# Two attention items to a step, TensorE's step in four stretches of one tile shape, lag of one step, scores masked from PSUM

## The edit

Two items (eight heads, `g0` and `g0 + 1` of one chunk) form a pair, so that there are 16 pairs where there were 32 items. In slot s, TensorE runs, with fills between: the scores of pair s (tiles of 32 rows); the carried-state products of pair s and the turned queries of pair s-1 (128 x 128 tiles), beside the fills; the weights of pair s-1 (tiles of 64 rows); and then P and D and the state update of pair s and the C state and output of pair s-1 (tiles of 32 columns). The carried C state is now added up by VectorE in SBUF, no longer in PSUM, and its products are cut from 64 into 32 columns. Scores and weights share one PSUM tile of two banks. The copy of the scores by ScalarE is gone: VectorE masks them twice out of PSUM. The masks, the P and D tiles and the weights have one buffer of double size in place of two. ScalarE, VectorE and GpSimd take the same work in instructions of twice the width, and tables give each fill its slot and its turn in it.

The diff, cut to its core (removed lines are mostly left out; they are the functions printed above):

```diff
+NPAIR = U * NG // 2 * NCU
+PER_U = NPAIR // U
+PAIR_UPDATES = NG // 2 * (NC - 1)
+FIRST_SLOT, BRANCH_SLOT, END_SLOT = -2, 7, 30
+
+FILL_AT = {("xt", 0): (-2, 0.2), ("left", 0): (-2, 0.6), ("kv", 0): (-2, 0.7),
+           ("left", 1): (-1, 0.3), ("kv", 1): (-1, 0.4), ("left", 2): (-1, 0.5),
+           ("kv", 2): (0, 0.1), ("left", 3): (0, 0.2), ("kv", 3): (0, 0.6),
+           ("wo", 0): (5, 0.0), ("xt2", 0): (7, 0.0),
+           ("gu", 0): (7, 0.6), ("gu", 1): (7, 0.7), ("gu", 2): (7, 0.8), ("gu", 3): (7, 0.9),
+           ("h1", 0): (8, 0.8), ("h1", 1): (8, 0.9), ("h2", 0): (9, 0.8), ("h2", 1): (10, 0.1), ("w3", 0): (10, 0.9)}
+FIRST_AT = {("xt", 0): (-1, 0.0), ("left", 0): (-1, 0.1), ("right", 0): (-1, 0.2), ("left", 1): (-1, 0.3),
+            ("right", 1): (-1, 0.4), ("kv", 0): (-1, 0.5), ("kv", 1): (-1, 0.6),
+            ("left", 2): (0, 0.1), ("right", 2): (0, 0.2), ("left", 3): (0, 0.3), ("right", 3): (0, 0.4),
+            ("kv", 2): (0, 0.6), ("kv", 3): (0, 0.7)}
+BESIDE_AT = {("h1", 0): (10, 0.5), ("h1", 1): (11, 0.5), ("h2", 0): (12, 0.5), ("h2", 1): (14, 0.5), ("w3", 0): (16, 0.5)}
+LAST_AT = {("xt2", 0): (8, 0.0), ("gu", 0): (9, 0.0), ("gu", 1): (9, 0.1), ("gu", 2): (10, 0.0), ("gu", 3): (10, 0.1),
+           ("h1", 0): (11, 0.0), ("h1", 1): (12, 0.0), ("h2", 0): (14, 0.0), ("h2", 1): (15, 0.0), ("w3", 0): (16, 0.0)}
+NORM_AT = {"ln1": -3, "ln2a": 5, "ln2b": 6, "ln3": 10}
+BESIDE_NORM = {"ln3": 19}
+LAST_NORM = {"ln2a": 6, "ln2b": 7, "ln3": 17}
+FIRST_NORM = {"ln1": -2}
...
+F_BANKS = 2
+X_BANK, T_BANK, OE_BANK, SK_BANK = 2, 3, 4, 5
+FIRST_BANKS = {("left", 0): 1, ("right", 0): X_BANK, ("left", 1): T_BANK, ("right", 1): OE_BANK, ("kv", 0): 0, ("kv", 1): 1,
+               ("left", 2): 0, ("right", 2): T_BANK, ("left", 3): 1, ("right", 3): OE_BANK}
...
+def pair_at(s):
+
+    if not 0 <= s < NPAIR:
         return None
...
-        score = sb("score", [P, 2, 2, P])
-        pm, dm, wt = sb("pm", [P, 2, 4, P]), sb("dm", [P, 2, 4, P]), sb("wt", [P, 2, 4, P])
+        kn, vn = sb("kn", [P, 2, NCU, NG, P]), sb("vn", [P, 2, NCU, NG, P])
+        kk = sb("kk", [P, 2, 8, 2, DK])
+        pm, dm, wt = sb("pm", [P, 8, P]), sb("dm", [P, 8, P]), sb("wt", [P, 8, P])
         skbd = sb("skbd", [P, NG, 2, 2, 2 * DK])
         ebd = sb("ebd", [P, NG, 2, 2, DK])
-        qpn = sb("qpn", [P, 2, 2, P])
+        qpn = sb("qpn", [P, 4, P])
         ot = sb("ot", [P, 2, NG, TU])
         silu = sb("silu", [P, 2, TU])
         pre = sb("pre", [P, 4, TU])
...
-        a_v, w_v = aw_v[:, 0], aw_v[:, 1]
-        x_v = ps_x[:, 0:2 * P].rearrange("p (r t) -> p r t", r=2)
-        t_v = ps_o[:, P:3 * P].rearrange("p (r t) -> p r t", r=2)
+        ps_x, ps_t = bank("ps_x"), bank("ps_t")
+        ps_oe, ps_sk = bank("ps_oe"), bank("ps_sk")
+        ps_f = [bank("ps_f0"), bank("ps_f1"), ps_x, ps_t, ps_oe, ps_sk]
+        aw_v = ps_aw[:].rearrange("p k (y t) -> p y k t", y=4)
+        x_v = ps_x[:].rearrange("p (y t) -> p y t", y=4)
+        t_v = ps_t[:].rearrange("p (y t) -> p y t", y=4)
+        o_v = ps_oe[:, 0:2 * P].rearrange("p (i t) -> p i t", i=2)
+        e_v = ps_oe[:, 2 * P:2 * P + 4 * DK].rearrange("p (y f) -> p y f", y=4)
         sk_v = ps_sk[:].rearrange("p (g r f) -> p g r f", g=NG, r=2)
-        e_v = ps_e[:, 0:NG * 2 * DK].rearrange("p (g r f) -> p g r f", g=NG, r=2)
         f_v = [b[:, 0:TU].rearrange("p (c d) -> p c d", c=NCU) for b in ps_f]
         f_2 = [b[:].rearrange("p (n t) -> p n t", n=2) for b in ps_f]
 
...
+            def scores(s, u, j, g0, c, cu):
 
                 b = u % 2
                 if cu == 0:
...
+                    pe.wait_ge(s_leftc, NG * u + g0 + 2)
+                    pe.wait_ge(s_rightc, NG * u + g0 + 2)
+                for y in range(4):
+                    g, r = g0 + y // 2, y % 2
+                    for hh in range(2):
+                        q = 64 * hh + DK
+                        m = mm(aw_v[:, y, hh, :], left[q:q + DK, b, g, r, cols(cu)], right[q:q + DK, b, g, r, cols(cu)],
+                               start=True, stop=True)
                 m.then_inc(s_a, 1)
 
...
+            def carried(s, u, j, g0, c, cu):
+
+                pe.wait_ge(s_skbd, update_number(s - 2) + 1)
+                pe.wait_ge(s_p, s)
+                pe.wait_ge(s_d, s)
+                for y in range(4):
+                    g, r = g0 + y // 2, y % 2
+                    mm(x_v[:, y, :], skbd[:, g, r].rearrange("p a b -> p (a b)"), right[:, u % 2, g, r, cols(cu)],
+                       start=(y == 0), stop=False, skip_group_check=True)
+
+            def turn_qp(s, u, j, g0, c, cu):
+
+                k = update_number(s)
+                pe.wait_ge(s_p, s + 1)
+                if s == 0:
+                    wait_read(0, "right", 2)
+                if k >= 1:
+                    pe.wait_ge(s_qpn, k)
+                for y in range(4):
+                    g, r = g0 + y // 2, y % 2
+                    m = nc.tensor.transpose(t_v[:, y, :], left[:, u % 2, g, r, cols(cu)], ident)
+                m.then_inc(s_t, 1)
+
+            def weights(s, u, j, g0, c, cu):
+
+                pe.wait_ge(s_p, s + 1)
+                pe.wait_ge(s_d, s + 1)
+                if s + 1 < NPAIR:
+                    pe.wait_ge(s_m, s + 2)
+                for y in range(4):
+                    g, r = g0 + y // 2, y % 2
+                    for hh in range(2):
+                        q = 64 * hh
+                        m = mm(aw_v[:, y, hh, :], left[q:q + 64, u % 2, g, r, cols(cu)], right[q:q + 64, u % 2, g, r, cols(cu)],
+                               start=True, stop=True)
+                m.then_inc(s_w, 1)
+
+            def pd(s, u, j, g0, c, cu):
+
                 if cu == 0:
...
+                    pe.wait_ge(s_kn, NG * u + g0 + 2)
+                pe.wait_ge(s_m, s + 1)
+                if s == 0:
+                    wait_read(0, "right", 0)
+                elif c == 0:
+                    pe.wait_ge(s_p, s)
+                    pe.wait_ge(s_d, s)
+                for y in range(4):
+                    g, r = g0 + y // 2, y % 2
                     for part, src in ((0, dm), (1, pm)):
                         for hh in range(2):
                             q, h = 64 * hh + DK * part, 2 * r + hh
...
+                            m = mm(x_v[q:q + DK, y, :], kn[:, u % 2, cu, g, h * DK:(h + 1) * DK], src[:, 2 * y + hh, :],
+                                   start=(c == 0 and y == 0), stop=True, skip_group_check=True)
                 m.then_inc(s_pd, 1)
 
...
+            def update_sk(s, u, j, g0, c, cu):
+
+                k = update_number(s)
                 pe.wait_ge(s_kk, k + 1)
                 if k >= 1:
                     pe.wait_ge(s_skbd, k)
...
+                for y in range(4):
+                    g, r = g0 + y // 2, y % 2
                     for hh in range(2):
                         h, q = 2 * r + hh, 64 * hh
                         opens = c == 0 and g == 0 and r == 0
...
+                        kh = kn[:, u % 2, cu, g, h * DK:(h + 1) * DK]
+                        mm(sk_v[q:q + DK, g, r, :], kh, kk[:, k % 2, 2 * y + hh].rearrange("p a b -> p (a b)"),
                            start=opens, stop=True, skip_group_check=True)
                         m = mm(sk_v[q + DK:q + 2 * DK, g, r, 0:DK], kh, kh, start=opens, stop=True, skip_group_check=True)
                 m.then_inc(s_sk, 1)
 
...
+            def update_e(s, u, j, g0, c, cu):
+
+                k = update_number(s)
+                pe.wait_ge(s_qpn, k + 1)
+                for y in range(4):
+                    g, r = g0 + y // 2, y % 2
+                    for hh in range(2):
+                        h = 2 * r + hh
+                        for q in (64 * hh, 64 * hh + DK):
+                            mm(e_v[q:q + DK, y, :], qpn[:, y, q:q + DK], vn[:, u % 2, cu, g, h * DK:(h + 1) * DK],
+                               start=True, stop=True, skip_group_check=True)
+
+            def outputs(s, u, j, g0, c, cu):
                 b = u % 2
                 if cu == 0:
...
+                    pe.wait_ge(s_vn, NG * u + g0 + 2)
+                if s == 0:
+                    wait_read(0, "right", 3)
+                else:
+                    pe.wait_ge(s_ot, s)
+                    if update_number(s) >= 1:
+                        pe.wait_ge(s_ebd, update_number(s) if c < NC - 1 else PAIR_UPDATES * (u // HALVES + 1))
+                if c < NC - 1:
+                    update_e(s, u, j, g0, c, cu)
+                pe.wait_ge(s_wt, s + 1)
                 if c:
...
+                    for i in range(2):
+                        for h in range(4):
+                            mm(o_v[DK * h:DK * h + DK, i, :], ebd[:, g0 + i, h // 2, h % 2, :], right[:, b, g0 + i, h // 2, cols(cu)],
+                               start=(i == 0), stop=False, skip_group_check=True)
+                for i in range(2):
+                    for h in range(4):
```

(150 more changed lines are left out.)

226 lines of the change are left out of this document (34 added, 192 removed).

## The program it belongs to

```python
GAMMA = 0.99                       # H = 16 heads, DK = DV = 32, D = 128, HID = 512
def step(carry, qkv):
    S_K, C_QV, G = carry
    q_t, k_t, v_t = qkv
    C_prev = GAMMA * C_QV
    k_C = jnp.einsum('bhk,bhkv->bhv', k_t, C_prev)
    G = GAMMA * G + k_t[..., :, None] * k_C[..., None, :]
    S_K = GAMMA * S_K + k_t[..., :, None] * k_t[..., None, :]
    C_QV = C_prev + q_t[..., :, None] * v_t[..., None, :]
    S_C = jnp.einsum('bhij,bhjv->bhiv', S_K, C_QV)
    o_t = jnp.einsum('bhk,bhkv->bhv', q_t, S_C - G)
    return ((S_K, C_QV, G), o_t)
...
h = jax.nn.silu(_tlin(x, w1_w, w1_s)) * _tlin(x, w2_w, w2_s)
h = jax.nn.gelu(_tlin(h, h1_w, h1_s), approximate=False)
h = jax.nn.gelu(_tlin(h, h2_w, h2_s), approximate=False)
return _tlin(h, w3_w, w3_s)
...
x = x + _layernorm(_L0_attn_ref(_layernorm(x, axis=-1), Wq, Wk, Wv, Wo), axis=-1)
x = x + _layernorm(_L0_ffn_ref(_layernorm(x, axis=-1), ...), axis=-1)
```

## The kernel as it stood

| what | before |
|---|---|
| time of the kernel, median of 3 runs | 272.54 us (271.27 to 273.83) |
| span of the profiled execution, slowest core | 269.9 us (8 cores: 263.6 to 269.9) |
| TensorE busy | 235.2 us, 87% of the span |
| VectorE, ScalarE, GpSimd busy | 172.1, 156.1, 111.5 us |
| chain of waits, share of TensorE / ScalarE / VectorE / issue | 56% / 15% / 12% / 11% |
| mean granted TensorE clock of the 8 cores | 0.926 to 0.952 |

### One profiled run, no edit

One profiled execution on the slowest core, in us unless ns is written; L12 is line 12 of the kernel. 1 busy time (PEld: TensorE's weight loads), 2 busy tenths in 40 slices (PEclk: granted clock), 3 DMA queues, 4 the chain that ended last, 5 costly groups with the idle time before them and its releaser, 6 DMA issues.

```text
span 269.9 us, 7184 instructions; the slowest of 8 cores (263.6 to 269.9 us)
## 1 busy us (share of the span) xinstructions
PE 235.2 (87%) x2801; PEld 185.3 (69%) x2801; DVE 172.1 (64%) x405; ACT 156.1 (58%) x359; POOL 111.5 (41%) x131
## 2 busy tenths in 40 slices
PE   6689959898699999869999999869999999696990
PEld 2678847676477867548788778647877776566990
DVE  5369687789758587494455745564546757473664
ACT  3235984866176667856966774926545548323920
POOL 1296296578238221245664131543631104372011
PEclk9687988979689999995999999977999999999998
DMA  6993000000000000000000000000000000000001
GB/s 141 248 338 108 4 0 4 2 2 0 2 0 4 2 2 1 4 0 2 0 2 2 2 0 2 5 19 2 2 0 2 2 2 0 23 0 1 2 3 40
DMA packets 5826, 6.63 MB, mean 25 GB/s; under 512 B 544, under 2 KB 3872, under 8 KB 5792
## 3 DMA queue, kind: packets, MB, share of 16 engines
q1 hardware_dynamic: 5792, 6.15, 7.9%
HBM read 5.62 MB, written 0.52 MB: 23 GB/s over the span
## 4 chain that ended last, share of the span: by engine, by line
PE 56%; ACT 15%; DVE 12%; issue 11%; DMA 2%; POOL 2%; SPq 0%; POOLq 0%; ACTq 0%; DVEq 0%
PE ps_x L369 7%; PE ps_x L364 7%; PE ps_aw L345 7%; PE ps_f L327 6%; PE ps_f L328 5%; PE ps_aw L412 4%; ACT right L678 4%; PE ps_o L430 3%; PE ps_o L427 3%; PE ps_e L445 2%; PE ps_f L498 2%; ACT left L674 2%; DMA left<-w_kv 2%; PE ps_f L326 2%; PE ps_o L400 2%
## 5 line engine op out<-in xcount | busy, mean ns | idle before, releaser
L907 POOL TENSOR_TENSOR root<-ve,minus_half 128x2 f32<-128x2 f32 x16 | 11.1, 692 | 83.1 <-DVE ve L741 66.2
L838 DVE TENSOR_TENSOR pm<-score,table 128x512 f32<-128x512 f32 x32 | 28.6, 893 | 25.7 <-ACT score L667 25.7
L674 ACT ACTIVATE left<-ps_x 32x256 f32<-32x256 f32 x64 | 24.1, 377 | 23.8 <-PE ps_x L369 23.2
L852 DVE TENSOR_TENSOR wt<-ps_aw,table 128x512 f32<-128x512 f32 x32 | 22.0, 687 | 18.8 <-PE ps_aw L412 18.6
L839 DVE TENSOR_TENSOR dm<-score,table 128x512 f32<-128x512 f32 x32 | 31.8, 994 | 0.0
L667 ACT ACTIVATE score<-ps_aw 128x512 f32<-128x512 f32 x32 | 19.1, 598 | 21.3 <-PE ps_aw L345 21.3
L912 POOL TENSOR_TENSOR right<-right,table 128x512 f32<-128x512 f32 x12 | 15.3, 1276 | 36.9 <-ACT right L609 36.8
L345 PE MATMUL ps_aw<-right,left 32*128 32x128 f32 x256 | 24.4, 310 | 6.2 <-DVE wt L852 6.1
L369 PE MATMUL ps_x<-dm,kn 128*32 128x128 f32 x256 | 26.7, 301 | 0.4 <-DVE right L775 0.4
L369 PE MATMUL ps_x<-pm,kn 128*32 128x128 f32 x256 | 26.7, 302 | 0.0
L412 PE MATMUL ps_aw<-right,left 64*128 64x128 f32 x256 | 24.1, 308 | 1.3 <-DVE wt L852 1.3
(11 more groups left out here) (202 smaller groups left out, 649.2 us busy)
## 6 DMA issues: line engine op xcount, KB each, us to landing
table<-tables SPq DMA_DIRECT2D x1, 744.0 KB, 7.4
left<-w_left SPq DMA_DIRECT2D x2, 256.0 KB, 5.7
left<-w_kv SPq DMA_DIRECT2D x2, 256.0 KB, 7.0
gel<-w SPq DMA_DIRECT2D x2, 256.0 KB, 9.5
pre<-h SPq DMA_DIRECT2D x2, 256.0 KB, 8.8
ot<-h SPq DMA_DIRECT2D x2, 256.0 KB, 7.6
x<-h SPq DMA_DIRECT2D x2, 256.0 KB, 7.6
out<-outt SPq DMA_DIRECT2D x4, 128.0 KB, 2.1
```

The source lines that it names most:

```text
L674: m = fn(left[q:q + DK, u % 2, g, :, t], x_v[q:q + DK, :, :], ACT.Copy)
L838: tt(pairs(pm[:, n % 2]), score[:], per_head(pmask[:, c, :]), ALU.mult)
L852: tt(pairs(wt[:, n % 2]), w_v, per_head(tri), ALU.mult).then_inc(s_wt, 1)
```

## On the chip

Change in run time: -3.1%.

| what | before | after |
|---|---|---|
| time of the kernel, median of 4 runs each | 271.9 us (271.18 to 273.83) | 263.5 us (262.33 to 264.51) |
| ratio after / before | | 0.9685 (95% interval 0.9629 to 0.9742) |
| mean span of the 8 cores, profiled execution | 266.6 us | 259.3 us |
| granted TensorE clock of the 8 cores | 0.926 to 0.952 | 0.867 to 0.909 |

The account below looks back on a forecast made before the run. The prediction took TensorE to bound the kernel and summed over its list: 272.5 us, less 27 us saved by the pairs, plus 5 us given back for the masks, gives 250 us, range 238 to 264.

Parts of the forecast that it names:

- TensorE bounds the kernel: Whole kernel: TensorE is busy for 235.2 of 269.9 us, VectorE for 172.1, so only TensorE's list is summed.
- Changes of tile shape cost time: TensorE's P and D products: each of eight shape changes costs 0.1 to 0.2 us; sorting takes a pair from 3.1 to 2.0 us.
- 27 us off TensorE's list: TensorE's products over 16 pairs: 2.0 us saved a pair, 32 us, less where no state is carried, about 27 us.
- Start and tail unchanged: Kernel's start and tail: nothing added, since their fills stay a serial chain.
- Two masks of 2.7 us: VectorE's score masks before the weights: about 2.7 us, mostly covered by fills and other products; 0.3 us a pair, 5 us back.
- The strongest way to a slower time: Masks bare on TensorE's list, 1.5 us a pair, 24 us; pairs save only 12 us; about 284 us; slower at 0.09.

## Looking back

### Why the prediction was wrong

The forecast was 250 us with a range of 238 to 264; the kernel took 263.5 us, inside the range at its upper edge, and gained 3.2% where 8% was forecast. That the time still fell into the range is in part luck: more came off TensorE's list than the sum had, and far more was given back. The main cause of the measured outcome: the step in pairs of items takes 34.3 us off TensorE's attention products (133.9 to 99.6 us, mean of the cores), and the way in which the fills (the projections and the feed-forward network) are laid between them takes most of it back, 20.9 us in waits of TensorE ahead of fills (7.7 to 28.6 us) and 6.3 us because the fills' own products took longer, mostly at the lower clock. That it is the placing, and VectorE's order above all, is shown by two kernels with all work in place: with one step of 0.41 us of VectorE, the low half of a transposed input, moved in six slots from behind the two score masks to between them the kernel took 250.3 us, and with the fills strung out over more slots, and the norms shifted with them, it took 247.8 us.

Point by point:

- **TensorE bounds the kernel, so the sum goes over TensorE's list.** Right for busy time (209.6 of 261.9 us after the change, VectorE 144.3), but less so for the chain of waits that sets the time: there TensorE's share fell from 56% to 50% and VectorE's rose from 12% to 23%, and taking work off VectorE alone gave 12.5 us.
- **Changes of tile shape cost time, and sorting takes four turns of 0.78 us (3.1 us) to about 2.0 us a pair.** Right, and a little better than that. In the trace of the changed kernel the sixteen narrow products of a pair take 0.89 us and the four wide ones 0.89 us at full clock, 1.8 us together. With the wide products put back among the narrow ones, TensorE's attention work grew by 12.1 us, 1.0 us in each of 12 pairs, and the kernel took 278.6 us. This agrees with the Trainium skill, TensorEngine Tiling (Array Packing), Key Properties: "Changing tiling mode (not just tile) drains the TensorE".
- **27 us off TensorE's list.** Too small by 7.3 us: the attention products fell by 34.3 us, 13.8 us of it in the carried products, P and D (44.8 to 31.0 us), 6.4 us in the outputs, 5.0 us in the C state, whose products were cut from 64 to 32 columns, and 4.3 us in the scores. So all but the carried products, P and D, put at about 1.0 us a pair, gave 20.5 us or 1.3 us a pair. How much of that is changes of shape no run shows.
- **Start and tail unchanged.** Right: 16.5 to 16.0 us and 37.0 to 38.0 us.
- **Two masks of 2.7 us, mostly covered by the fills, so 0.3 us a pair or 5 us given back.** This is the step that failed. The masks took 2.4 us. It asked only whether the attention products would wait for them, and these gave back nothing: they waited 10.5 us a core before and after. But it took the fills as filler that covers waits, and they have chains of their own. A transpose waits for a norm of VectorE; a projection waits for the low half of its input; and each fill waits for one of two banks, which ScalarE and VectorE must have read. Before, attention products of other items stood between the fills. After the change up to five fills stand back to back, and one to four stand right behind the scores, when VectorE starts 2.4 us of masks. In one such slot the k/v projection stood still for 2.27 us, until a step of 0.41 us behind both masks was done. All in all 20.9 us of waits came back where the sum had 5 us.
- **The strongest way to a slower time, 24 us of masks bare on TensorE's list.** Its size was near the 20.9 us of waits that came, and its cause half right: without one of the two masks (D then reads the mask of P) the kernel took 251.0 us. The place was wrong: that kernel's waits fell by 5.5 us ahead of fills and by 1.2 us ahead of attention products. And it is the place of the masks in the list more than their length, since moving the small step between them, with both masks kept, gave as much (13.2 us) as taking a mask away (12.5 us). Its other half, changes of shape nearly free, did not come.
- **No term for the clock.** The sum took TensorE's durations as fixed. With the change the half-clock time of the attention part rose from 24.3 to 43.3 us. Filling four of the waits with 7.3 us of dummy products, with no cause of a wait removed, took half clock down to 26.0 us and the kernel to 259.7 us, so 17.3 us of half clock were worth 6.9 us of TensorE's time; by that price, an estimate, the 19.0 us more of half clock cost about 7.6 us, the larger part of it within the 6.3 us by which the fills' products grew and the rest within the attention products.

How much of the 20.9 us belongs to which chain is settled only in part. With the feed-forward fills alone strung out the kernel took 258.7 us, so the two banks refilled back to back are a quarter to a third of what a better placing gives. Moving the first norm one slot up, which had looked like an easy part, made it 267.2 us: the waits ahead of fills fell by 4.0 us and those ahead of attention products rose by 6.0 us, since the norm then stood ahead of the masks, and its steps took 4.7 us in place of about 1.1 us while GpSimd was at work. The two good placings were not tried together. The lag of one step was not tried apart either: that it costs little rests on the attention products' waits, 10.5 us before and after.

### What to carry to other kernels

When work is merged into fewer, wider steps, do not stop at the steps' own handshakes: list for each piece of interleaved work what must be read or made before the next piece can start, and where that stands in the other engine's list. A wide instruction at the head of an in-order list delays every small step behind it, and a small step that frees a buffer belongs ahead of or between the wide ones. Price waits of TensorE higher than their length if the granted clock falls behind them; here each us at half clock cost 0.4 us.

### What the runs showed of the hardware

**The clock falls behind waits of one to three microseconds.** Three stretches of after, around the slot shown above (length, busy us and count of each engine, then the granted clock, share of the DMA engines and GB/s):

```profile
86.00:93.00 7.00, 3.32 (x56) 2.73 (x56) 5.72 (x11) 4.38 (x9) 1.87 (x3) 1.00 0.00 0
93.00:100.00 7.00, 4.97 (x27) 4.80 (x28) 0.43 (x2) 3.24 (x7) 1.64 (x2) 0.76 0.01 2
100.00:107.00 7.00, 5.32 (x48) 4.63 (x50) 2.70 (x5) 2.65 (x5) 5.58 (x9) 0.52 0.00 0
```

TensorE was busy for 3.32 of 7 us at the full 2.4 GHz, with the wait of 2.27 us among them, and then got the lower level of 1.2 GHz for about half of the next stretch (0.76 in the mean) and for nearly all of the one behind it (0.52). No wait ahead of a fill in this kernel was longer than 2.7 us. Before the change half clock took 24.3 us of the attention part, after it 43.3 us, and with dummy products in four of the waits 26.0 us. This agrees with the Trainium skill, TensorE: Matmul & The Clock Gate, What's actually happening, which says that the throttled state is the default and activity releases it.

**Masks out of PSUM lasted the same each time, and VectorE's steps from SBUF did not.** The 128x1024 masks of the scores that read PSUM lasted 1207 to 1225 ns in after. In before the 128x512 masks whose operands both lay in SBUF lasted from 676 to 1681 ns:

```profile
L856 DVE TENSOR_TENSOR pm<-ps_aw,table x16: 1207/1225/1225, 17.6 to 206.0; 128x1024 f32<-128x1024 f32 x16
```

```profile
L838 DVE TENSOR_TENSOR pm<-score,table x32: 676/694/1681, 17.6 to 221.6; 128x512 f32<-128x512 f32 x32
```

(Both from the view of one source line; the three numbers are the shortest, median and longest in ns.) The long ones fall where GpSimd is at work: before the change the mask for D that started at 34.89 us lasted 1.76 us, beside GpSimd's split of a weight (from 34.49 us, for 1.60 us), and the one at 28.60 us lasted 0.68 us, with GpSimd idle. In the same way a step on 128x2 elements, which lasted 160 ns at its median, lasted up to 1115 ns in after. The Trainium skill, SBUF — State Buffer, Who interferes with whom, says that a VectorE instruction with two SBUF inputs contends with a GpSimd instruction that reads SBUF, and one with at most one SBUF input (outside certain modes) does not; the trace agrees. So a mask out of PSUM is also one that GpSimd did not hold up here; what that was worth in time no run shows apart.
